# Leaving out the filling matmuls between the mixer and the experts

## The diff under test

The helper `keep_warm` and its three calls are taken out. All other instructions, their order on each engine and their waits stay as they are.

```diff
-            def keep_warm(q, n, times):
-                for _ in range(times):
-                    t.matmul(bank[q][n], idn, xT[:, 0, :], start=True, stop=True)
-
...
             mlp_out(1)
-            keep_warm(0, 3, 3)
             transpose_xh(0)
             project_qkv(0)
             transpose_xh(1)
             project_qkv(1)
-            keep_warm(0, 0, 4)
             transpose_att(0)
             project_att(0)
-            keep_warm(0, 3, 5)
             transpose_xh2(0)
             route(0)
             experts(0, 0, 3)
```

## The computation

```python
# mixer
u = einsum('btd,edh->ebth', x, W_in) + b_in
h = associative_scan(lam * h + gamma * u)             # complex
out = Re(h) @ W_mid[0] - Im(h) @ W_mid[1] + u[2] + ...
y = gelu(out @ w1_w + w1_b) @ w2_w + w2_b + out
x = layernorm(x + layernorm(y) * ln_g + ln_b)
# attention, over the 8 sequences as positions
q, k, v = split(layernorm(x) @ qkv_weight.T)          # 16 heads of 8, 4 KV heads
attn = softmax(causal(q @ k.T * scale)) @ v
hidden = x + attn @ proj_weight.T
# experts
t = layernorm(hidden)
gate = softmax(t @ router_weight.T)                   # the two largest are kept
moe = sum_e gate_e * (gelu(t @ moe_w1[e]) @ moe_w2[e])
x = layernorm(x + hidden + moe)
```

## Baseline

| what | value |
|---|---|
| time, median of 3 runs | 161.62 us (161.07 to 161.68) |
| time of the profiled execution | 160.83 us |
| its span on the slowest core (core 4) | 158.8 us |
| spans of cores 0 to 7 | 153.2, 152.2, 157.0, 158.7, 158.8, 158.7, 153.0, 151.8 us |
| mean granted TensorE clock of cores 0 to 7 | 0.921, 0.931, 0.878, 0.866, 0.880, 0.879, 0.921, 0.930 |
| TensorE matmul busy, page's core | 131.7 us (83% of the span), 582 instructions |
| VectorE, ScalarE, GpSimd busy | 103.6, 62.2, 58.5 us |
| the chain that ended last | TensorE 57%, VectorE 18%, issue 10%, GpSimd 5%, ScalarE 5% |

### Its profile

One profiled execution on the slowest core, in us unless ns is written; L12 is line 12 of the kernel. 1 busy time (PEld: TensorE's weight loads), 2 busy tenths in 40 slices (PEclk: granted clock), 3 DMA queues, 4 the chain that ended last, 5 costly groups with the idle time before them and its releaser, 6 DMA issues.

```text
span 158.7 us, 1883 instructions; the slowest of 8 cores (151.8 to 158.8 us)
## 1 busy us (share of the span) xinstructions
PE 131.7 (83%) x582; PEld 94.1 (59%) x582; DVE 103.6 (65%) x337; ACT 62.2 (39%) x135; POOL 58.5 (37%) x59
## 2 busy tenths in 40 slices
PE   0375999999999895189946999999999999999930
PEld 0223444444436364174515788998999899999920
DVE  2899973899899967789996999151134950003372
ACT  3015126400031395855035738449630555553300
POOL 6000024650000272819933993339358053330020
PEclk9996999999999999959996598888888888888886
DMA  6899999000000000000000000000000010000001
GB/s 61 283 285 325 321 339 334 14 0 0 0 0 4 0 2 0 0 0 2 4 0 0 0 0 0 0 4 2 0 0 0 2 37 33 0 0 0 0 0 66
DMA packets 4041, 8.41 MB, mean 53 GB/s; under 512 B 448, under 2 KB 1472, under 8 KB 3776
## 3 DMA queue, kind: packets, MB, share of 16 engines
q1 hardware_dynamic: 4032, 8.31, 17.0%
HBM read 7.78 MB, written 0.52 MB: 52 GB/s over the span
## 4 chain that ended last, share of the span: by engine, by line
PE 57%; DVE 18%; issue 10%; POOL 5%; ACT 5%; DMA 1%; POOLq 1%; DVEq 0%; ACTq 0%
PE sums L938 16%; PE rest L1040 14%; PE sums L1025 5%; PE rest L954 4%; PE sums L1026 4%; PE sums L1027 4%; POOL rs L288 2%; ACT xprev L804 2%; DVE scores L574 2%; DVE st L526 2%; PE rest L961 1%; PE sums L973 1%; DMA vecs<-vecs_dram 1%; DVE etmp L395 1%; DVE prod L232 1%
## 5 line engine op out<-in xcount | busy, mean ns | idle before, releaser
L1040 PEld LDWEIGHTS rest<-ew,xprev 128*128 128x128 f32 x240 | 33.7, 219 | 1.1
L1040 PE MATMUL rest<-ew,xprev 128*128 128x128 f32 x240 | 33.8, 304 | 0.0
L288 POOL TENSOR_TENSOR rs<-var_eps,minus_half 128x4 f32<-128x4 f32 x10 | 10.6, 1055 | 45.3 <-DVE var_eps L539 45.3
L660 DVE SCALAR_TENSOR_TENSOR z<-rest,gates,z 128x128 f32<-128x128 f32 x28 | 8.0, 345 | 27.6 <-PE rest L1040 27.6
L938 PE MATMUL sums<-xprev,tableT 128*128 128x512 f32 x56 | 25.9, 610 | 0.0
L847 ACT ACTIVATE xprev<-sums 128x512 f32<-128x512 f32 x32 | 18.7, 607 | 15.0 <-PE sums L1027 14.9
L938 PEld LDWEIGHTS sums<-xprev,tableT 128*128 128x128 f32 x56 | 10.7, 199 | 11.6 <-issue 11.6
L1025 PE MATMUL sums<-l_high,ew_low 128*128 128x512 f32 x32 | 15.9, 497 | 0.6 <-POOL l_low L320 0.6
L315 POOL TENSOR_TENSOR z<-z,post 128x512 f32<-128x512 f32 x8 | 10.3, 1284 | 14.3 <-ACT post L839 14.3
L1026 PE MATMUL sums<-l_low,ew_high 128*128 128x512 f32 x32 | 14.3, 448 | 0.0
L1027 PE MATMUL sums<-l_high,ew_high 128*128 128x512 f32 x32 | 14.3, 447 | 0.0
(11 more groups left out here) (167 smaller groups left out, 224.5 us busy)
## 6 DMA issues: line engine op xcount, KB each, us to landing
xprev<-xprev_dram SPq DMA_DIRECT2D x14, 256.0 KB, 9.1
ew<-ew_dram SPq DMA_DIRECT2D x2, 1024.0 KB, 13.4
xT<-xT_dram SPq DMA_DIRECT2D x2, 256.0 KB, 5.0
x_in<-x_dram SPq DMA_DIRECT2D x1, 512.0 KB, 10.2
out<-z SPq DMA_DIRECT2D x4, 128.0 KB, 1.8
mixw<-mixw_dram SPq DMA_DIRECT2D x1, 384.0 KB, 8.6
win<-win_dram SPq DMA_DIRECT2D x1, 192.0 KB, 8.3
attw<-attw_dram SPq DMA_DIRECT2D x1, 164.0 KB, 10.6
```

Of the source, the lines that this page charges most:

```text
L288: g.tensor_tensor(rs[:, n, half(q)], var[:, half(q)], minus_half[:], ALU.pow).then_inc(rstd_sem, 1)
L660: return v.scalar_tensor_tensor(res[:, n, :], moe_bank(q, e, n)[:, cols(n)], gates[:, n, e:e + 1], res[:, n, :], ALU.mult, ALU.add)
L1040: last = t.matmul(moe_bank(q, e, n)[:, cols(n)], hT[:, q, e % 2, f, cols(n)], ew2[:, e, f, :], start=(f == 0), stop=(f == NF - 1))
```

## Timing with the edit

New time over old: 0.9604, so faster.

| | before | after |
|---|---|---|
| time, median | 161.64 us (161.07 to 161.68) | 155.19 us |
| time of the profiled execution | 160.83 us | 155.12 us |
| its span on the slowest core | 158.8 us (core 4) | 153.3 us (core 3) |
| spans of the eight cores | 151.8 to 158.8 us | 150.1 to 153.3 us |
| mean granted clock of cores 0 to 7 | 0.921, 0.931, 0.878, 0.866, 0.880, 0.879, 0.921, 0.930 | 0.884, 0.884, 0.884, 0.854, 0.894, 0.905, 0.876, 0.883 |

The ratio is 0.9604, 95% interval 0.9564 to 0.9643. Single executions of both kernels had some cores at a lower clock and stand outside the ratios: one of the changed kernel's first four (163.52 us, cores 2 and 3 at mean clocks of 0.791 and 0.801, so without any filler), and in the later series, at 167 us and more, 6 of 87 with the twelve fillers and 1 of 24 without.

What follows compares the result with a forecast made beforehand. Between mixer and experts, hand-overs among engines were taken to set the end. Transposes +0.57 us and projection about 0.2 us gave +0.8 us, plus about 0.1 us for a later clock rise: 161.62 + 0.9 = 162.5 us, range 161.0 to 163.9 us.

Steps and rivals of the forecast that it cites:

- The base: Whole kernel: 161.62 us taken as the starting time, with the time-setting cores running the experts at 0.81.
- The other side: Experts: less matmul work beforehand delays or relieves the 0.81 limit, about 160.6 us; chance of over 0.5% faster 0.20.
- Lower clock for the short work: Ahead of the experts: attention projection and transposes behind it fall to the low clock, a factor of 1.87.
- The transposes: Transposes at 84.11, in the chain before the experts: 0.66 us becomes 1.23 us, +0.57 us.
- The projection and the transposes ahead of it: Attention projection from 76.61, +1.0 us, and transposes ahead, some +0.2 us: about 0.2 us shows in the chain.
- A later rise of the clock in the experts: Experts: about 0.1 us added for cores whose clock rises later without the fillers.

## Looking back

### Why the prediction was wrong

The main cause of the measured 4% is a lower clock of TensorE in the kernel before, on the four cores that set its time, and not time that the twelve filling matmuls took or saved. In the profiled execution of the kernel before, TensorE of cores 2, 3, 4 and 5 was granted 0.81 of its clock from 96 to 98 us on, and these cores took 64.0 to 64.4 us for the experts, while the other four, at 1.00, took 57.0 to 57.2 us. That is 7.1 us on the cores that set the time. In the changed kernel all eight had 1.00 and took 57.1 to 57.3 us, and the hand-over between mixer and experts, where the fillers had stood, took 30.33 us against 30.39 us. The unchanged kernel, run again on three other occasions, took 155.29, 155.32 and 155.14 us; profiled in one of them it had 1.00 in the experts on every core, fillers and all. Against those executions the change was worth a ratio of 0.9949 and 0.9968, some 0.3 to 0.5% faster, and an unchanged copy gave 0.9979. So the fillers alone do not bring the 0.81 on; whether they had a share in it in the first comparison is not shown, and what set it off there stays open.

The prediction was 162.5 us, within 161.0 to 163.9 us, slower. Point by point:

- **The base failed.** It added its terms to 161.62 us, and so took the 0.81 for a property of the kernel that stays. It was a property of those executions: on the later occasions the same program took some 6.4 us less. That is most of the 7.3 us by which the forecast is off; the other 0.9 us are its terms for slower work, of which nothing came through, as the points below show.
- **The other side, as the prediction priced it.** It allowed that less matmul work beforehand might delay or relieve the 0.81 clock for a third of the difference between slow and fast cores, at 160.6 us. That clock was absent altogether after the change, so the size was too small, and the reason offered is not shown: on the later occasions it was absent with twelve and with 24 fillers too.
- **Lower clock for the short work: right.** The prediction expected the attention projection and the transposes behind it to fall to the 0.50 clock. Without the fillers they do. The eight matmuls of the attention projection went from 1.16 to 2.08 us, and the four transposes ahead of the router from 0.66 to 1.12 us.
- **The transposes, forecast to put 0.57 us on the chain: given back a few steps later.** The chain of waits of core 0, before the change,

```profile
85.30 0.67 PE rest L978 x4
...
87.58 1.67 POOL l_low L320
```

and after it:

```profile
84.08 1.13 PE rest L978 x4
...
86.82 1.27 POOL l_low L320
```

The transposes cost 0.46 us more, and GpSimd's subtraction behind them, three steps on in the chain, takes 0.40 us less. The timelines of VectorE and GpSimd show with what it had collided. The unchanged kernel, core 0:

```profile
87.22 0.69 DVE L601 TENSOR_TENSOR post<-post,srec 128x512 f32<-128x512 f32 x1
87.37 1.66 POOL L320 TENSOR_TENSOR l_low<-xprev,l_high 128x512 fp32r<-128x512 f32 x1 [4.08 <-ACT l_high L801]
```

The changed kernel, core 0:

```profile
86.21 0.69 DVE L601 TENSOR_TENSOR post<-post,srec 128x512 f32<-128x512 f32 x1
86.82 1.26 POOL L320 TENSOR_TENSOR l_low<-xprev,l_high 128x512 fp32r<-128x512 f32 x1 [4.54 <-ACT l_high L801]
```

With the fillers GpSimd starts 0.15 us behind the start of VectorE's product, overlaps with it for 0.54 us and takes 1.66 us. Without them it starts 0.61 us behind, overlaps for 0.08 us and takes 1.26 us. On core 0 of the unchanged kernel VectorE's next product (L232, from 88.16 us) runs beside the subtraction as well, for 0.87 us; on core 1 it does so for only 0.18 us, and the subtraction takes 1.66 us all the same, so it is the first overlap that counts. On all eight cores it was 1.65 to 1.66 us with the twelve fillers and 1.26 us after the change. The Trainium skill, "SBUF — State Buffer", section "Who interferes with whom", says that a VectorE instruction with two inputs in SBUF and a GpSimd instruction that reads SBUF block each other on a shared port; the 0.40 us gained by 0.46 us less overlap agree with that. Here the port is the page's explanation, the durations are the trace's.

- **The projection and the transposes ahead of it, forecast to show 0.2 us: nothing.** The projection takes 0.92 us longer, but the transposes ahead of it no longer wait behind fillers (on core 4 they started 0.65 us after VectorE had their input before the change, at 75.33 against 74.68 us, and 0.06 us after it now, at 72.97 against 72.91 us), and VectorE, working on the scores, still reaches its result without a wait: the 0.94 us of scores run straight into the residual sum (0.61 us) in both chains.
- **A later rise of the clock in the experts, forecast at 0.1 us: nothing seen.** The experts took 57.09 us on the mean after the change, and 57.02 us in the unchanged kernel at a clock of 1.00. They start at a clock of 0.50 with and without the twelve fillers, as the prediction had it.

Together the hand-over between mixer and experts, forecast 0.8 us longer, took 30.33 us against 30.39 us, means of eight cores. What makes up the 0.3 to 0.5% that the change gained against executions at the full clock stays open; hand-over and experts together differ by only 0.1 us between the profiles (87.42 to 87.50 us without fillers, 87.54 us with).

### What to carry to other kernels

Before a difference of some per cent is put down to a change, compare the granted clock of every core in the stage where the time went, in both traces: here four cores of one execution at 1.00 and four at 0.81, doing the same work in 57 and 64 us, said already that the kernel before could take some 6 us less unchanged. A base time is as much a part of a forecast as its terms, and it deserves the same question: will this row be there next time? And matmuls put in to hold the clock up are worth only what the clock is at the point of use: these twelve let it fall to 0.50 right ahead of the experts, and the faster transposes that they did buy ran a later step into a collision, 1.66 us instead of 1.26 us.

### What the runs showed of the hardware that was not expected

- The 0.81 clock held for two cores of each die (2, 3 and 4, 5) in one execution, while the other two of each die stayed at 1.00 through the same stage. The same program ran elsewhere without it, on all cores.
- A GpSimd subtraction of 128x512 elements took 1.65 to 1.66 us when a VectorE product overlapped it for 0.54 us, and 1.26 us when it overlapped for 0.08 us, on each of eight cores.
- Holding the clock at 1.00 right into the experts (24 fillers) shortened them by only 0.65 us on the mean, and the delays in the hand-over took back 0.35 us of it.
